# An eight-core transformer layer: the first feed-forward matrix split into a part of the inputs and a routed part, the keys' way through HBM halved, and a new order of all engines

## The chip, the cores and the metric

The kernel runs as one program on all 8 cores of one Trainium2 chip (cores 0 to 3 are one die, 4 to 7 the other). Each core computes 8 of the 64 batch rows, without exchange between cores. The metric is the device time of the slowest core, in microseconds.

## The reference, cut to what matters

Each batch row has 64 tokens of 256 features (`x`) and 256 context tokens. A layer has three parts, each added to its input: cross attention from the tokens to the context, causal self attention, and a feed-forward with routed low-rank terms. The last part, shortened:

```python
xn = layernorm(x)
g = softmax(xn @ gate_w.T + gate_b)            # 8 experts
top, idx = top_k(g, 2)
base = xn @ wi.T + bi                          # 256 -> 1024
for k in range(2):                             # both chosen experts
    za = xn @ lora_A[idx_k].T                  # 256 -> 16
    h_k = relu(base + za @ lora_B[idx_k].T)    # 16 -> 1024
    y_k = h_k @ wo.T + bo
out = x + (top_1 + top_2) * (y_1 + y_2)
```

Here `base` does not depend on the routing; only the term with `lora_B` does. Both experts are weighted with the sum of the two gate values, so the kernel adds their ReLU results ahead of `wo`.

## The kernel before, in words

A core works on 4 units (`u` = 0 to 3) of 2 batch rows, which fill the 128 partitions with 2 x 64 tokens. Steps whose names begin with `x_` are cross attention, `a_` self attention, `f_` feed-forward; the first number behind a name is the unit. Each engine runs its own list of steps, written out in `ORDER`, and steps of different units are interleaved: while unit 3 is in cross attention, unit 2 is in self attention and unit 1 in its feed-forward. An engine takes its steps strictly in that order, and each step begins with the semaphore waits it needs, so that a step that waits holds up everything behind it on its engine. All DMAs are issued by SyncE (`sp`), in its own order, under the same rule.

**Keys and queries through HBM.** Cross attention has 16 heads of 16 features. `x_scores.u.m` multiplies two of 16 tiles (2 batch rows x 8 pairs of heads), with 96 stacked rows of keys (`kst`), 96 of queries (`qst`) and 32 mask rows (from row 96 on) as one contraction. From unit 1 on the stacking is done by DMAs: `stack_k_out` writes the split keys `kT` to `k_hbm` (L480), `stack_k_in` reads them back regrouped into `kst` (L470, two DMAs of 512 and 256 KB), `stack_q_out` and `stack_q_in` do so for queries (L490, L470: 256 and 128 KB), and `stack_mask` (L464) fills the mask rows, 256 KB. The three that write `kst` and `qst` wait until all 8 score steps of the unit before are done, because the buffers are single.

**PSUM.** There are eight banks: `ps_s` (scores), `ps_t` (turned probabilities), `ps_o` (outputs of attention), `ps_p` (two, projections), `ps_a` (two, self attention), `ps_f` (feed-forward). In unit 3, which has no next unit beside it, some steps use other banks.

**Feed-forward of a unit** on TensorE: `f_turn` (L949) transposes the normalised input, `f_z` multiplies it with `lora_A` and the gate, then the routing is computed by ScalarE and VectorE (`f_logits`, `f_exp`, `f_route`), and `f_turn_z` (L967) transposes the routed terms `zr`. `f_first.u.n`, for each half n of the 1024 features, is one matmul for the bias (L983), 24 f16 matmuls for `base` and 12 for the first expert's term, all in `mm3` (L583 to L585); `f_relu` copies it out through ReLU on ScalarE (L1224), `f_second` adds 12 matmuls for the difference to the second expert, VectorE adds its ReLU (L1552), and `f_y` (L1014) multiplies by `wo`. `f_final` (L1560) finishes the output, `store` sends it.

**Matmuls that fill.** `warm_up` (L598) and the 14 steps `keep_warm` (L606, four 128x512 matmuls each into `ps_o`) produce nothing that is used.

Of the kernel before, what the change touches and what calls it, by code (L numbers as in the profile page):

```python
# [1746 lines left out]
```

## Time and profile before

| what | us |
|---|---|
| median of 3 runs | 241.14 |
| the runs | 240.5, 269.12, 241.14 |
| the profiled execution | 240.5 |
| its span, core 6 (slowest) | 238.7 |
| spans of cores 0 to 7 | 238.4, 235.8, 234.8, 238.0, 238.4, 237.3, 238.7, 236.7 |
| TensorE busy, core 6 | 222.5 |
| VectorE, ScalarE, GpSimd busy | 146.9, 130.6, 70.4 |

The span runs from the first to the last instruction of a core. Busy time of TensorE is the union of its matmuls with their drain, so two matmuls that overlap count once. The whole execution is 1.8 us longer than the span of its slowest core.

### The profile page before, as it was taken

The numbers are of one execution on the slowest core, as the hardware profiler recorded it, in microseconds if no ns is written. First come the engines' busy times: TensorE is split into PE (matmuls) and PEld (weight loads), VectorE is DVE, ScalarE is ACT, GpSimd is POOL, SyncE is SP. The second block draws the span as 40 slices with busy tenths as digits, with TensorE's granted clock in tenths as the row PEclk, the third lists the DMA queues.
The fourth block names the chain that finished last, engine by engine and source line by source line (L and its number), as shares of the span: only waits on it lengthen the run. The fifth ranks groups of instructions, "written<-read, shape, count | busy, mean of one in ns | idle before, by whom it ended". The sixth has DMA issues, their size and how long they took to land.

```text
span 238.7 us, 5274 instructions; the slowest of 8 cores (234.8 to 238.7 us)
## 1 busy us (share of the span) xinstructions
PE 222.5 (93%) x2057; PEld 152.2 (64%) x2057; DVE 146.9 (62%) x429; ACT 130.6 (55%) x342; POOL 70.4 (29%) x93
## 2 busy tenths in 40 slices
PE   0799998699999999999998999999999999998999
PEld 0266646476457654588786757876677856776495
DVE  0238473373467769469968966689955589624521
ACT  2037987268897257876944897357564055310120
POOL 5211145040799313437100241630246500101000
PEclk9999999979999999999999999999999999999999
DMA  5789918999501276001191000000000000000000
GB/s 96 239 190 256 355 50 215 302 183 376 187 20 49 74 200 238 4 1 44 49 250 39 0 0 4 3 25 3 0 3 0 0 25 4 0 3 22 0 3 22
DMA packets 14153, 21.08 MB, mean 88 GB/s; under 512 B 1024, under 2 KB 10928, under 8 KB 14128
## 3 DMA queue, kind: packets, MB, share of 16 engines
q1 hardware_dynamic: 14128, 20.74, 30.7%
q8 instruction: 16, 0.26, 0.5%
q14 instruction: 9, 0.07, 0.1%
HBM read 16.79 MB, written 2.90 MB: 82 GB/s over the span
## 4 chain that ended last, share of the span: by engine, by line
PE 71%; DVE 12%; ACT 5%; POOL 5%; issue 4%; DMA 3%; SPq 1%; DVEq 0%; POOLq 0%
PE ps_a L939 6%; PE ps_p L651 5%; PE ps_p L835 4%; PE ps_f L1014 4%; PE ps_t L753 4%; PE ps_p L639 4%; PE ps_p L848 4%; PE ps_o L606 3%; PE ps_p L864 3%; DMA ctxT<-in_ctxT 3%; PE ps_f L583 3%; PE ps_o L773 3%; PE ps_f L585 2%; PE ps_f L584 2%; PE ps_s L737 2%
## 5 line engine op out<-in xcount | busy, mean ns | idle before, releaser
L1100 ACT ACTIVATE S<-S,x_nmx 128x256 f32<-128x256 f32 x64 | 32.2, 506 | 12.3 <-DVE x_nmx L1351 11.9
L1351 DVE CUSTOM_DVE_ANT_0 S<-ps_s,bias 128x256 f32<-128x256 f32 x64 | 25.0, 420 | 20.4 <-PE ps_s L737 12.3
L1666 POOL TENSOR_TENSOR a_len<-a_len,half 128x8 f32<-128x8 f32 x16 | 27.9, 1746 | 1.3
L1116 ACT ACTIVATE pT<-ps_t 128x512 f32<-128x512 f32 x32 | 18.9, 592 | 10.5 <-PE ps_t L753 10.4
L753 PE MATMUL ps_t<-ident,S 128*128 128x128 f32 x128 | 20.1, 281 | 1.6 <-ACT pT L1116 1.0
L753 PEld LDWEIGHTS ps_t<-ident,S 128*128 128x128 f32 x128 | 14.8, 143 | 6.5 <-ACT S L1100 3.5
L639 PE MATMUL ps_p<-ctxT,wk 128*128 128x512 f32 x32 | 17.5, 676 | 1.2 <-DMA ctxT<-in_ctxT 1.2
L737 PE MATMUL ps_s<-kst,qst 128*128 128x256 f16 x64 | 12.7, 282 | 3.0 <-issue 3.0
L651 PE MATMUL ps_p<-wv,ctxT 128*128 128x256 f32 x64 | 15.3, 384 | 0.0
L1639 POOL TENSOR_SCALAR a_rs<-a_mv 128x1 f32<-128x1 f32 x8 | 1.8, 225 | 44.9 <-DVE a_mv L1292 44.9
L939 PE MATMUL ps_a<-a_wo,aoT 128*128 128x256 f32 x64 | 14.6, 381 | 0.2 <-DVE aoT L1467 0.2
L939 PEld LDWEIGHTS ps_a<-a_wo,aoT 128*128 128x128 f32 x64 | 11.9, 190 | 2.8 <-issue 1.0
L606 PE MATMUL ps_o<-qT 128*128 128x512 f16 x56 | 13.6, 379 | 0.0
L864 PE MATMUL ps_p<-a_wv,aT 128*128 128x512 f32 x28 | 13.4, 599 | 0.0
L835 PE MATMUL ps_p<-a_wk,aT 128*128 128x512 f32 x28 | 13.3, 599 | 0.0
L848 PE MATMUL ps_p<-a_wq,a_nT 128*128 128x512 f32 x28 | 13.3, 596 | 0.0
L651 PEld LDWEIGHTS ps_p<-wv,ctxT 128*128 128x128 f32 x64 | 11.7, 190 | 1.8 <-issue 0.5
L1100 ACT ACTIVATION_READ_ACCUMULATOR S<-S,x_nmx 128x1 f32 x64 | 12.5, 195 | 0.0
L1672 POOL TENSOR_TENSOR aN<-aS,a_sum 128x128 f32<-128x128 f32 x4 | 3.7, 935 | 28.2 <-DVE a_sum L1458 28.2
L1413 DVE TENSOR_REDUCE a_len<-a_work 128x8 f32<-128x512 f32 x16 | 10.7, 677 | 2.0 <-ACT a_work L1159 1.9
L1073 ACT ACTIVATE kT<-ps_p 128x512 f16<-128x512 f32 x8 | 4.8, 594 | 12.9 <-PE ps_p L639 12.9
L583 PE MATMUL ps_f<-zT,f_loraB 128*128 128x128 f16 x56 | 11.2, 219 | 0.1
(248 smaller groups left out, 543.8 us busy)
## 6 DMA issues: line engine op xcount, KB each, us to landing
ctxT<-in_ctxT SPq DMA_DIRECT2D x4, 512.0 KB, 9.3
k_hbm<-kT SPq DMA_DIRECT2D x3, 512.0 KB, 3.7
kst<-k_hbm SPq DMA_DIRECT2D x3, 512.0 KB, 6.7
kst<-negm SPq DMA_DIRECT2D x4, 256.0 KB, 3.5
bias<-table SPq DMA_DIRECT2D x4, 256.0 KB, 7.9
stage<-in_f_wiT SPq DMA_DIRECT2D x1, 1024.0 KB, 10.6
a_wo<-in_a_wo SPq DMA_DIRECT2D x1, 1024.0 KB, 13.0
a_wq<-in_a_wq SPq DMA_DIRECT2D x1, 1024.0 KB, 9.1
```

The costliest lines, as they stand in the source:

```text
L606: mm(ps_o[:], qT[:, 0, 0, 0].rearrange("p h q -> p (h q)"), qT[:].rearrange("p k g b h q -> p (k g b h q)")[:, 0:512], start=True, stop=True)
L639: last = mm(ps_p[1 - g][:], wk[:, c, g * P:(g + 1) * P], ctxT[:, u % 2, c, :], start=(c == 0), stop=(c == KD - 1))
L651: last = mm(ps_p[1 - n][:, j * D:(j + 1) * D], ctxT[:, u % 2, c, t * P:(t + 1) * P], wv[:, c, :], start=(c == 0), stop=(c == KD - 1))
L753: last = turn(ps_t[:, (t % 2 * 2 + c) * P:(t % 2 * 2 + c + 1) * P], S[:, t % S_BUFS, c * P:(c + 1) * P], ident[:])
L835: last = mm(ps_proj(u, "k", n)[:], aT[:, c, :], a_wk[:, c, n * 512:(n + 1) * 512], start=(c == 0), stop=(c == KD - 1))
L848: last = mm(ps_proj(u, "q", n)[:], a_nT[:, c, :], a_wq[:, c, n * 512:(n + 1) * 512], start=(c == 0), stop=(c == KD - 1))
L864: last = mm(ps_proj(u, "v", n)[:], aT[:, c, :], a_wv[:, c, n * 512:(n + 1) * 512], start=(c == 0), stop=(c == KD - 1))
L939: mm(ps_a[1][:, 0:D], aoT[:, c, :], a_wo[:, c, :], start=(c == 0), stop=False)
L1100: go(S[:, t % S_BUFS, :], S[:, t % S_BUFS, :], ACT.Exp, bias=x_nmx[:, t:t + 1], scale=-1.0, accum_out=x_sum[:, t:t + 1]).then_inc(sem["exp ...
L1116: go(pT[:, first:first + 2].rearrange("p t c m -> p (t c m)"), ps_t[:], ACT.Copy)\
L1351: nc.vector.tensor_tensor_reduce(out=S[:, t % S_BUFS, :], in0=ps_s[:, t % 2 * TK:(t % 2 + 1) * TK], in1=bias[:, pair, :], scale=-1.0, scal ...
L1666: tt(ln, ln, half[:, 0:8], ALU.pow).then_inc(sem["a_len"], 1)
```

## The change

**The first feed-forward matrix in two steps.** `f_first` becomes `f_base` (bias and 24 matmuls) and `f_lora` (12). In units 0 to 2 they follow each other in one bank, nearly always directly. In unit 3 `f_turn`, `f_z` and `f_turn_z` use `ps_p[1]`, the halves' hidden sums use `ps_p[0]` and `ps_s`, and both `f_base.3` steps stand ahead of `f_turn_z.3`.

**Keys and mask in halves.** `stack_mask`, `stack_k_out` and `stack_k_in` take a half g (pairs 4g to 4g + 3), with semaphores of their own. Half 0 waits for six of the eight score steps of the unit before, half 1 for all. TensorE waits for half 0 at `x_scores.u.0` and for half 1 at `x_scores.u.2`. The queries stay whole and wait for all eight.

**The order** of every engine is new. Both lists of SyncE and the last part of TensorE's are shown.

```diff
-    piece.0 load_ident load_rel load_ctx.0 load.0 piece.3 piece.1 piece.2 store_table load.1 load_ctx.1
-    stack_mask.0 gather_bias.0 load_pack gather_bias.1 piece.9 load_pick piece.7 load_nullv stack_q_out.1
-    stack_k_out.1 stack_mask.1 stack_q_in.1 stack_k_in.1 piece.4 piece.5 piece.8 piece.10 piece.6 load.2
-    load_alibi load_ctx.2 load_ctx.3 stack_mask.2 stack_q_out.2 load.3 stack_k_out.2 stack_q_in.2 stack_k_in.2
-    load_f_wo stack_q_out.3 stack_k_out.3 stack_mask.3 stack_q_in.3 stack_k_in.3 store.0 store.1 store.2 store.3
+    piece.0 load_rel load_ctx.0 load.0 load_ident load_nullv piece.2 piece.1 store_table load.1 stack_mask.0.1
+    stack_mask.0.0 load_pack gather_bias.0 gather_bias.1 load_pick load_ctx.1 piece.9 piece.7 stack_q_out.1
+    stack_mask.1.0 stack_k_out.1.0 stack_k_out.1.1 stack_q_in.1 stack_k_in.1.0 piece.3 stack_k_in.1.1
+    stack_mask.1.1 piece.5 piece.4 load.2 piece.6 piece.8 load_ctx.2 piece.10 stack_mask.2.1 load_alibi
+    stack_mask.2.0 stack_k_out.2.0 stack_q_out.2 stack_k_in.2.0 stack_q_in.2 stack_k_out.2.1 load.3
+    stack_k_in.2.1 load_ctx.3 load_f_wo stack_k_out.3.0 stack_q_out.3 stack_mask.3.0 stack_k_in.3.0
+    stack_k_out.3.1 stack_mask.3.1 stack_q_in.3 stack_k_in.3.1 store.0 store.1 store.2 store.3
```

(`piece.3` is `wo`, 4 to 6 are `a_wq`, `a_wk`, `a_wv`, 7 is `a_wo`, 8 `f_zw`, 9 `f_wi`, 10 `f_loraB`.)

```diff
 # TensorE, around the first and second boundary between units
-    x_scores.0.7 x_pv.0.1 x_pv.0.2 x_turn_probs.0.6 x_turn_inv.0 x_turn_probs.0.7 x_v.1.0
-    x_pv.0.3 x_spread_inv.0 x_v.1.1 null_turn x_scores.1.0 x_out.0 x_scores.1.1 x_turn_probs.1.0 x_scores.1.2
-    null_project x_turn_probs.1.1 x_scores.1.3 a_turn.0.0
+    x_scores.0.7 x_turn_probs.0.6 x_v.1.0 x_turn_probs.0.7
+    x_turn_inv.0 x_pv.0.2 x_pv.0.3 x_spread_inv.0 x_v.1.1 x_scores.1.0 x_out.0 x_scores.1.1 x_turn_probs.1.0
+    null_project a_turn.0.0 x_turn_probs.1.1 x_scores.1.2
...
+    x_scores.2.7 f_z.0 x_v.3.0 x_turn_probs.2.6 a_scores.1.0 x_turn_inv.2 x_v.3.1
+    x_turn_probs.2.7 x_scores.3.0 f_turn_z.0 x_pv.2.2 x_spread_inv.2 x_pv.2.3 x_scores.3.1 f_base.0.0 f_lora.0.0
...
 # TensorE, from f_y.1 on
-    a_out.2 f_y.1 a_turn_kq.3.0.0 f_turn.2 a_v.3.0 a_turn_kq.3.0.1 f_z.2 a_turn_kq.3.1.0 a_turn_kq.3.1.1 a_v.3.1
-    a_scores.3.0 keep_warm.0 f_turn_z.2 keep_warm.1 a_scores.3.1 f_first.2.0 keep_warm.2 f_second.2.0
-    keep_warm.3 a_turn_probs.3.0 f_first.2.1 a_turn_probs.3.1 a_turn_nulls.3 f_second.2.1 a_pv.3 keep_warm.4
-    a_out.3 f_y.2 f_turn.3 keep_warm.5 f_z.3 keep_warm.6 keep_warm.7 keep_warm.8 keep_warm.9 f_turn_z.3
-    keep_warm.10 f_first.3.0 f_first.3.1 f_second.3.0 f_second.3.1 f_y.3 keep_warm.11 keep_warm.12 keep_warm.13
+    f_y.1 a_turn_kq.3.0.0 f_turn.2 keep_warm.0 a_turn_kq.3.1.0 f_z.2 a_turn_kq.3.0.1 a_turn_kq.3.1.1 a_v.3.1
+    a_scores.3.0 keep_warm.1 f_turn_z.2 keep_warm.2 a_scores.3.1 f_base.2.0 f_lora.2.0 keep_warm.3 f_second.2.0
+    keep_warm.4 a_turn_probs.3.0 f_base.2.1 a_turn_probs.3.1 f_lora.2.1 a_turn_nulls.3 keep_warm.5 a_pv.3
+    f_second.2.1 a_out.3 f_y.2 f_turn.3 keep_warm.6 keep_warm.7 f_z.3 keep_warm.8 f_base.3.1 f_base.3.0
+    f_turn_z.3 keep_warm.9 f_lora.3.0 f_lora.3.1 f_second.3.0 f_second.3.1 f_y.3 keep_warm.10 keep_warm.11
+    keep_warm.12 keep_warm.13
```

`a_v.3.0` moves from behind `f_turn.2` to ahead of `f_base.1.1`. On ScalarE `null_values` moves from behind `x_copy_inv.0` to ahead of `x_exp.0.4`. On VectorE `make_id16` (which waits for the identity) moves behind `setup_table`, and `f_final.2` keeps its place between `f_norm.3` and `f_split_turned.3`.

```diff
+        def ps_r(u):
+            return ps_p[1] if u == LAST else ps_f
         def ps_h(u, n):
-            return ps_s if u == LAST and n == 1 else ps_f
+            return (ps_p[0], ps_s)[n] if u == LAST else ps_f
...
+            def half_free(u, g):
+                if seen(u - 1):
+                    sp.wait_ge(sem["scores_done"], at("scores_done", u - 1, XTILES // 2 - 2 + 2 * g))
-            def stack_k_in(u):
-                sp.wait_ge(sem["scores_done"], at("scores_done", u - 1, XTILES // 2))
-                sp.wait_ge(sem["k_out"], at("k_out", u - 1, 16))
-                get(kst[0:32], k_hbm, 0, "k_stacked")
-                get(kst[32:96], k_hbm, 0, "k_stacked")
+            def stack_k_in(u, g):
+                half_free(u, g)
+                sp.wait_ge(sem[f"k_out{g}"], at(f"k_out{g}", u - 1, 16))
+                for to, first in ((kst[0:32], 0), (kst[32:96], 0)):
+                    sp.dma_start(to[:, QUAD * g:QUAD * (g + 1)].rearrange("p r n m -> p (r n m)"),
+                                 k_hbm.ap()[g].rearrange("k (r f) n -> (k r) (f n)", f=4)[first:first + to.shape[0]])\
+                        .then_inc(sem[f"k_stacked{g}"], 16)
...
             def f_turn(u):
                 pe.wait_ge(sem["f_normed"], at("f_normed", u, 1))
-                if seen(u - 1):
+                if u == LAST:
+                    pe.wait_ge(sem["av_copied"], at("av_copied", u, 4))
+                elif seen(u - 1):
                     pe.wait_ge(sem["y_sum"], at("y_sum", u - 1, 1))
...
-            def f_first(u, n):
+            def f_base(u, n):
...
+                if u == LAST:
+                    pe.wait_ge(sem["f_turned_copied"], at("f_turned_copied", u, 2))
+                    if n == 0:
+                        pe.wait_ge(sem["a_squared"], at("a_squared", u, 4))
+                    else:
+                        pe.wait_ge(sem["aq_spread"], at("aq_spread", u, 2))
+                elif n == 0:
                     pe.wait_ge(sem["z_turned_copied"], at("z_turned_copied", u, 2))
...
+            def f_lora(u, n):
+                if n == 0:
+                    pe.wait_ge(sem["z_turned_copied"], at("z_turned_copied", u, 2))
+                for j in range(4):
+                    f = (4 * n + j) * P
                     last = mm3(ps_h(u, n)[:, j * P:(j + 1) * P], lambda k: f_loraB[:, k, f:f + P],
                                lambda k: zT[:, k, 0, :], False, False, skip_group_check=True)
                 last.then_inc(sem["hid_first"], 1)
```

## Rows read from the trace of the kernel before

**Rows 1.** Page, part 1: busy us of each engine, share of the span, instructions.

```profile
PE 222.5 (93%) x2057; PEld 152.2 (64%) x2057; DVE 146.9 (62%) x429; ACT 130.6 (55%) x342; POOL 70.4 (29%) x93
```

**Rows 2.** Spans and clocks, by core.

```profile
core 3: 238.0 us, clock 1.000
...
core 6: 238.7 us, clock 0.993
```

**Rows 3.** Windows, core 6: length; PE, PEld, DVE, ACT, POOL busy; PEclk, DMA share, GB/s.

```profile
44.00:46.00 2.00, 0.77 (x4) 0.30 (x3) 0.59 (x2) 0.00 (x0) 0.00 (x0) 1.00 0.98 395
...
48.00:50.00 2.00, 1.83 (x9) 1.25 (x8) 1.61 (x7) 2.00 (x8) 0.08 (x1) 0.50 1.08 219
...
50.00:52.00 2.00, 2.00 (x8) 1.65 (x8) 1.79 (x5) 1.38 (x6) 1.75 (x3) 0.67 1.05 158
```

**Rows 4.** Chain of waits, core 6: start, length, what.

```profile
44.77 1.84 issue
...
126.91 1.11 issue
```

**Rows 5.** Chain of waits, core 3.

```profile
44.12 1.81 PE ps_p L651 x8
...
46.07 1.41 issue
...
126.52 0.75 issue
```

**Rows 6.** Timeline, SyncE's queue, core 6: start, length, queue, line, operation.

```profile
36.64 0.64 SPq L464 DMA_DIRECT2D kst<-negm  x1
...
37.38 1.39 SPq L470 DMA_DIRECT2D qst<-q_hbm  x2
...
43.11 1.05 SPq L514 DMA_DIRECT2D a_wv<-in_a_wkv  x1
...
48.34 0.35 SPq L444 DMA_DIRECT2D x_ld<-in_x  x1
```

**Rows 7.** DMA issues, core 6: count, size of each, median us to landing.

```profile
k_hbm<-kT SPq DMA_DIRECT2D x3, 512.0 KB, 3.7
...
a_wv<-in_a_wkv SPq DMA_DIRECT2D x1, 1024.0 KB, 17.3
...
q_hbm<-qT SPq DMA_DIRECT2D x6, 128.0 KB, 1.8
...
qst<-q_hbm SPq DMA_DIRECT2D x3, 128.0 KB, 4.6
```

**Rows 8.** Timeline, core 6, TensorE, start to unit 1.

```profile
12.31 0.63 PE L666 MATMUL ps_f<-ident,x_n 128*128 128x128 f32 x2
...
44.55 0.21 PE L613 MATMUL ps_a<-ident,pack 32*64 32x32 f32 x1
...
66.61 1.98 PE L864 MATMUL ps_p<-a_wv,aT 128*128 128x512 f32 x4
```

**Rows 9.** Timeline, core 6, unit 3's feed-forward.

```profile
218.56 0.41 PE L949 MATMUL ps_f<-ident,f_n 128*128 128x128 f32 x2 [0.61 <-DVE f_out L1560]
...
220.27 3.62 PE L606 MATMUL ps_o<-qT 128*128 128x512 f16 x16
...
224.34 0.44 PE L967 MATMUL ps_f<-ident,zr 128*128 128x128 f32 x2 [0.46 <-DVE zr L1546]
...
225.72 0.39 PE L983 MATMUL ps_f<-pack,f_bis 128*128 128x512 f16 x1
...
227.95 0.38 PE L983 MATMUL ps_s<-pack,f_bis 128*128 128x512 f16 x1
...
228.15 0.60 ACT L1224 ACTIVATE hT<-ps_f 128x512 f32<-128x512 f32 x1 [2.95 <-PE ps_f L585]
...
231.89 3.69 PE L1014 MATMUL ps_t<-f_wo,hT 128*128 128x256 f32 x16
...
235.41 2.75 PE L606 MATMUL ps_o<-qT 128*128 128x512 f16 x12
```

More of the change, by code:

```diff
@@ L76 @@
-    x_v.2.1 a_turn_kq.0.1.1 a_turn.1.0 a_scores.0.0 a_turn.1.1 a_k.1.0 a_scores.0.1 a_k.1.1 a_q.1.0 x_scores.2.0
-    a_q.1.1 a_turn_probs.0.0 a_v.1.0 x_scores.2.1 a_v.1.1 a_turn_probs.0.1 x_scores.2.2 x_turn_probs.2.0
-    a_turn_nulls.0 x_k.3.0 a_pv.0 x_turn_probs.2.1 x_turn.3 x_scores.2.3 a_out.0 x_turn_probs.2.2 x_scores.2.4
-    x_q.3 x_v.3.0 f_turn.0 x_turn_probs.2.3 x_pv.2.0 x_scores.2.5 x_turn_probs.2.4 a_turn_kq.1.0.0 f_z.0
-    x_scores.2.6 x_k.3.1 a_turn_kq.1.0.1 x_scores.2.7 a_turn_kq.1.1.0 x_turn_probs.2.5 x_pv.2.1 a_turn_kq.1.1.1
@@ L86 @@
-    x_scores.3.7 x_pv.3.1 a_turn_kq.2.0.0 x_turn_probs.3.6 f_turn.1 a_v.2.0 f_z.1 a_turn_kq.2.0.1
-    a_turn_kq.2.1.0 x_turn_inv.3 x_turn_probs.3.7 x_pv.3.2 a_turn_kq.2.1.1 x_pv.3.3 x_spread_inv.3 a_v.2.1
-    f_turn_z.1 a_scores.2.0 x_out.3 f_first.1.0 a_scores.2.1 a_turn.3.0 f_second.1.0 a_k.3.0 a_k.3.1
-    a_turn_probs.2.0 a_turn.3.1 f_first.1.1 a_turn_probs.2.1 a_q.3.0 a_turn_nulls.2 f_second.1.1 a_pv.2 a_q.3.1
-    a_out.2 f_y.1 a_turn_kq.3.0.0 f_turn.2 a_v.3.0 a_turn_kq.3.0.1 f_z.2 a_turn_kq.3.1.0 a_turn_kq.3.1.1 a_v.3.1
@@ new lines @@
+    a_turn_probs.0.0 x_k.3.0 a_turn_probs.0.1 a_turn_nulls.0 x_scores.2.3 x_turn_probs.2.1 x_turn.3 a_pv.0 x_q.3
+    a_out.0 x_scores.2.4 x_turn_probs.2.2 x_k.3.1 a_turn_kq.1.0.0 x_turn_probs.2.3 x_scores.2.5 f_turn.0
+    a_turn_kq.1.0.1 x_pv.2.0 a_turn_kq.1.1.0 x_turn_probs.2.4 x_scores.2.6 x_pv.2.1 a_turn_kq.1.1.1
+    x_turn_probs.2.5 x_scores.2.7 f_z.0 x_v.3.0 x_turn_probs.2.6 a_scores.1.0 x_turn_inv.2 x_v.3.1
+    x_turn_probs.2.7 x_scores.3.0 f_turn_z.0 x_pv.2.2 x_spread_inv.2 x_pv.2.3 x_scores.3.1 f_base.0.0 f_lora.0.0
@@ new lines @@
+    x_out.2 x_scores.3.2 x_turn_probs.3.0 f_second.0.0 a_scores.1.1 x_turn_probs.3.1 x_scores.3.3 f_base.0.1
+    a_turn.2.0 f_lora.0.1 x_turn_probs.3.2 a_k.2.0 a_turn.2.1 x_pv.3.0 f_second.0.1 x_turn_probs.3.3
+    x_scores.3.4 a_turn_probs.1.0 a_k.2.1 x_scores.3.5 x_turn_probs.3.4 a_turn_probs.1.1 a_q.2.0 a_turn_nulls.1
+    x_scores.3.6 a_q.2.1 a_pv.1 x_pv.3.1 x_turn_probs.3.5 x_scores.3.7 a_out.1 f_y.0 a_turn_kq.2.0.0
+    a_turn_kq.2.0.1 x_turn_probs.3.6 x_pv.3.2 f_turn.1 x_turn_probs.3.7 a_turn_kq.2.1.0 x_turn_inv.3 f_z.1
@@ L1022, in _ @@
                          a_turn_probs=a_turn_probs, a_turn_nulls=a_turn_nulls, a_pv=a_pv, a_out=a_out,
-                         f_turn=f_turn, f_z=f_z, f_turn_z=f_turn_z, f_first=f_first, f_second=f_second,
+                         f_turn=f_turn, f_z=f_z, f_turn_z=f_turn_z, f_base=f_base, f_lora=f_lora, f_second=f_second,
                          f_y=f_y)
```

220 lines of the change are left out of this document (110 added, 110 removed).

## The prediction

> **What bounds the kernel now.** I began with the engines' busy shares and the cores' spans: TensorE is busy 93% of the span, DVE 62%, ACT 55% [rows 1], and the slowest core, 6, takes 238.7 us where core 3 takes 238.0 [rows 2]. That 93% holds 66 matmuls that compute nothing (ten in `warm_up`, four in each of 14 `keep_warm` steps), so I read TensorE's instructions in order of time and asked, for each step of its written order, how long the next one came after it. From 47 us to 214 us the steps stand nearly back to back. Four places are left.
>
> First, the head of unit 1. In the chain of waits `x_scores.1.0` comes after 1.84 us of nothing, and `x_scores.3.0` after 1.11 us [rows 4]; on core 3 these are 1.41 and 0.75 us [rows 5]. SyncE's queue says why: mask, queries and keys of the next unit are sent for only when the last scores of the unit before are done, the mask at 36.64 and the queries at 37.38 us, with the keys behind [rows 6].
>
> Second, the clock. On core 6 the granted clock is 1.00 in the window with the idle time, then 0.50 and 0.67 in the two from 48 to 52 us [rows 3]: 2.4 GHz falls to 1.2. The loss is (0.50 + 0.33) x 2 us = 1.7 us. Core 3's mean clock is 1.000 [rows 2]; it is late for another reason, a later start: its `x_v.1.1` ends at 44.12 + 1.81 = 45.93 [rows 5], where core 6 is past it at 44.55 [rows 8].
>
> Third, the end. After `f_y.2` everything is one chain through unit 3's feed-forward [rows 9], with `keep_warm` filling the holes.
>
> Fourth, the last three `keep_warm` steps: twelve matmuls from 235.41, 2.75 us long, end at 238.16, 0.54 us ahead of the span's end [rows 9]. They end after the final DVE work, so they set the end.
>
> **The change part by part**, on core 6 and core 3; the profiled execution took 240.5 us, 1.8 us more than its span, and 0.6 less than the median of 241.14.
>
> *Start.* `load_ident` goes behind the first context, which is issued one place earlier; an issue of one DMA takes SyncE 0.35 us and more [rows 6]. TensorE's next stop, `x_turn.0`, needs the normalised input and starts at 12.31 [rows 8]; the identity now arrives behind `x_ld`, and DVE converts it first. I take -0.3 us. Bounds: -0.5, and +2.0 if the bias gathers, now behind the 384 KB pack but no longer behind the 512 KB context, arrive that much later (they are small pieces and scores wait for them).
>
> *Halved keys and mask, first boundary.* The scores run batch row 0 then 1, so key half 0 is free after pair 5 and half 1 after pair 7; half 0 of the mask leaves early. `x_scores.1.0` then needs queries and one key half, 384 + 384 KB, where it needed 1408 KB. If bytes set the time, (46.60 - 36.64) x 768/1408 = 5.4 us puts them in at 42.1; if one landing does (4.6 us for a query transfer, the keys some 1.5 us behind), at about 44. TensorE comes there at 44.55 [rows 8] and the 0.2 us of its last small step, less the start's gain, so the wait goes: -1.8 on core 6, -1.4 on core 3 (bounds 0 and these). With it goes the fall of the clock that follows: -1.7 on core 6, nothing on core 3. SyncE issues three more DMAs a boundary at 0.3 to 0.7 us each [rows 6]; they stand behind the queries and are wanted two score steps later. By the Trainium skill, "DMA: Bandwidth & Descriptors", "Anatomy of one DMA", a DMA costs about 2.0 us fixed beside its bytes, which speaks against halving. The row shows a whole 128 KB transfer in 1.8 us and 512 KB in 3.7 [rows 7], so the measurement decides for less. Were the 2.0 us paid in series by mask and queries at the second boundary, the sum would end 1.3 us higher, at 236.6 us.
>
> *Second boundary.* The queries still wait for the last scores, then for half a mask to be issued, and land 4.6 us after their issue: about 6.2 us after those scores. The new order puts 5.8 us of matmuls there (`x_v.3.0` and `x_v.3.1` at 1.8 each [rows 5], the rest turns, `f_z.0` and `a_scores`). A wait of 0.5 us is left: -0.6 on core 6, -0.4 on core 3. Bounds -1.1 and +0.7.
>
> *New order elsewhere.* Now `x_v.1.0` stands in the hole at unit 0's end and `null_project` covers unit 1's first exponentials. `null_values`, a long ScalarE copy, moves from that hole into unit 0's exponentials. Against a hole filled stand the order's other moves. I take -0.9; bounds -2.5 and +1.5, since some hundred waits of about 0.1 us are shuffled and I can't follow them all; 0.9 is an estimate, half of the 1.8 us hole ahead of `x_scores.1.0`, nearer to the packed end because the steps that fill holes can be named.
>
> *`a_v.3.0` and a fill step.* `a_v.3.0` (1.72 us without its drain) moves ahead of `f_y.1`: neutral, TensorE is full in both places. Its place is taken by `keep_warm.0`; ahead of `f_y.2` there are now six fill steps where there were five, and one is 0.86 us (three take 2.75 us less 0.17 of drain [rows 9]). Moved copies ahead of `a_pv.3` give 0.3 back: +0.6. Bounds 0 and +0.9.
>
> *The split, units 0 to 2.* The same 37 matmuls in the same bank; nothing.
>
> *The split, unit 3.* Between the end of `f_z.3` and `f_turn_z.3` lie 224.34 - 220.27 = 4.07 us of routing with four fill steps in them [rows 9]. One fill step and both bases replace these. `f_first.3.0` takes 227.95 - 225.72 = 2.23 us [rows 9]; its 512-wide bias matmul is 0.21 of it, leaving 36 at 0.056, so a base (the bias and 24) is 1.56, a routed term (12) 0.67, and the fill is 0.86 + 3.12 = 3.98: it fits into 4.07. After the routing 2 x 0.67 remains of 4.46; the 1.71 us from the end of `f_first.3.1` to `f_y.3` (231.89 - 230.18) stay. But the first ReLU (0.60 [rows 9]) had 2.23 of matmuls over it and now 0.67: +0.2. Net -2.9. `f_turn.3` in its own bank no longer waits for `f_final.2` (0.61 idle [rows 9]), but two fill steps stand ahead of `f_z.3` where one stood, and DVE still does `f_final.2` first: -0.1. Behind `f_y.3` there are four fill steps for three: +0.9. The tail gives -2.1; bounds -3.0 and -1.0. If the bases didn't fit, up to 1 us comes back.
>
> *Sum.* Core 6: -0.3 - 1.8 - 1.7 - 0.6 - 0.9 + 0.6 - 2.1 = -6.8, span 231.9. Core 3: -0.3 - 1.4 - 0.4 - 0.9 + 0.6 - 2.1 = -4.5, span 233.5. The slowest sets the time, so 233.5 + 1.8 = **235.3 us**, 5.8 under the median.
>
> **The rivals.**
>
> *The waits are only handed on.* ACT and DVE, full in unit 0, are late where the keys were; the idle time and the clock's fall stay, and order gains 0.5 instead of 0.9. Core 6: -0.3 - 0.5 + 0.6 - 2.1 = -2.3, 236.4 + 1.8 = 238.2 us. For it: ScalarE is 55% busy over the span though it has little left to do after unit 3's exponentials, so it is fuller than that early on [rows 1]. Against: `x_scores.1.0` needs nothing of unit 1 from ScalarE but the inverse sums, copied before. Chance 0.25.
>
> *The order packs better.* -2.5 instead of -0.9: 233.7 us. Chance 0.17.
>
> *The weights become late: slower.* `load.2` now stands ahead of `a_wv` on SyncE, and it waits for `x1_ready.0`; it went out at 48.34, where `a_wv` went at 43.11 [rows 6] and took 17.3 us to land [rows 7], at 60.4, for a use at 66.61 [rows 8]. Issued at 48 it would land at 65.3 while TensorE, with two waits gone, wants it near 61.9 (66.61 less 0.3, 1.8, 1.7 and 0.9 of the sum): 3.4 us of idle time, a fall of the clock (1.7), and `a_wk` and `a_wq`, now behind `wo` and wanted 4 to 5 us earlier, add 0.7 and a second fall: 235.3 + 7.5 = 242.8 us. Against: `f_zw` and `f_loraB` (648 KB) now come behind it, and its 17.3 us was time in the line, not its own. Slower than 241.14 from a landing of `a_wv` about 4.5 us after TensorE wants it. Chance 0.10.
>
> **How the numbers follow.** Forecast 0.48, the rest as above. 2% is 4.8 us: under 236.3 is faster, over 246.0 slower, and this is about what a measurement of this kernel can tell from no change. Faster: most of the forecast (0.39) and all of the better packing (0.17) make 0.56. Slower by over 2% takes half of the weights' case: 0.05. Within: 0.39. The range runs from the better packing with its start at -0.5 and tail at -3.0, 232.6, to the handed-on wait and 0.6 us of order lost, 238.8.
>
> **What would show it.** `x_scores.1.0` follows `x_v.1.1` with no idle time, and no core shows a clock of 0.50 there; the idle time ahead of `x_scores.3.0` is 0.5 us or less; L1014 for unit 3 starts about 3.3 us after the first f_loraB matmul of unit 3, and the span ends 7.7 us after it. Wrong would be a wait of TensorE on `a_wk`, `a_wq` or `a_wv`, a `bias` wait of DVE over 1 us, or `f_turn_z.3` waiting for the bases rather than for DVE's `zr`.

## The result, and the profile after

The changed kernel takes **237.8 us** (median; 237.3 to 238.4) where the kernel before takes 240.8 beside it: a ratio of **0.989** with a 95% interval of 0.984 to 0.994. It is faster, by 3.0 us and 1.1%, and 5.8 us were forecast. The time lies inside the range, but the size of the gain does not follow from the steps as they were priced.

The spans come first: two columns, span and mean granted clock of each core, answering to [rows 2].

```profile
core 0: 235.8 us, clock 0.993
core 1: 233.3 us, clock 0.993
core 2: 235.6 us, clock 0.993
core 3: 231.9 us, clock 0.993
core 4: 235.7 us, clock 0.993
core 5: 232.3 us, clock 1.000
core 6: 234.3 us, clock 1.000
core 7: 230.8 us, clock 1.000
```

Two things are to be seen. The cores lie 5.0 us apart, and before it was 3.9; the metric takes the worst of them. And five cores lost some clock, where four had before. The page's part 1 shows the same amount of work as [rows 1]:

```profile
PE 221.4 (94%) x2057; PEld 153.3 (65%) x2057; DVE 148.1 (63%) x429; ACT 130.9 (55%) x342; POOL 70.4 (30%) x93
```

So the waits have to be asked. TensorE's waits on core 0, the slowest (who waits, for what, total us, times, longest); the first and third row are the start of the program:

```profile
PE ps_s L604 <- DMA hT<-in_rel: 4.5, 1, 4.5
PE ps_s L753 <- issue: 2.4, 1, 2.4
PE ps_p L652 <- DMA ctxT<-in_ctxT: 2.4, 1, 2.4
PE ps_s L753 <- DMA qst<-q_hbm: 1.5, 1, 1.5
PE ps_o L819 <- DMA wo<-in_woT: 1.0, 1, 1.0
PE ps_f L596 <- DVE fT L1351: 0.6, 1, 0.6
```

`x_scores.1.0` (L753) still waits 2.4 us for its data; "issue" means that the view names no releaser. Behind it a wait stands that the kernel before did not have: `x_out.0` for `wo`, 1.0 us. `x_scores.3.0` waits 1.5 us for the queries, and `f_z.2` (L596) 0.6 us for VectorE. SyncE's queue of core 0 shows where `wo` went (start, duration of the issue):

```profile
36.41 1.24 SPq L481 DMA_DIRECT2D qst<-q_hbm  x2
37.75 0.96 SPq L509 DMA_DIRECT2D kst<-k_hbm  x2
38.75 0.59 SPq L527 DMA_DIRECT2D wo<-in_woT  x1
39.44 0.96 SPq L509 DMA_DIRECT2D kst<-k_hbm  x2
```

It is issued between the key halves, where before it was sixth on SyncE's list, and lands 8.16 us later. The chain of waits goes through it (start, duration):

```profile
38.75 8.16 DMA wo<-in_woT
46.91 0.14 issue
47.04 1.11 PE ps_o L819 x4
```

What `x_scores.1.0` itself waits for is key half 0, and not the queries. The DMAs of core 0 from 31 to 42 us (count, size of each, median us from issue to landing; the first row holds the second DMA of either key half):

```profile
kst<-k_hbm SPq DMA_DIRECT2D x2, 256.0 KB, 7.6
...
qst<-q_hbm SPq DMA_DIRECT2D x1, 128.0 KB, 4.4
```

The queries are there at 41.45. The second DMA of half 0, issued at 38.16, lands at 45.54, and `x_scores.1.0` starts at 45.63.

Busy time by windows of 2 us, core 0 (TensorE, weight load, DVE, ACT, POOL, granted clock, DMA share, GB/s), answering to [rows 3]:

```profile
44.00:46.00 2.00, 0.37 (x2) 0.13 (x2) 0.00 (x0) 0.00 (x0) 0.00 (x0) 1.00 1.09 281
46.00:48.00 2.00, 0.97 (x6) 0.79 (x6) 0.78 (x4) 1.49 (x5) 0.00 (x0) 1.00 1.01 324
48.00:50.00 2.00, 2.00 (x9) 1.85 (x8) 1.40 (x5) 0.39 (x2) 0.53 (x2) 0.50 0.96 342
50.00:52.00 2.00, 2.00 (x7) 1.60 (x6) 1.71 (x4) 0.88 (x4) 1.30 (x2) 0.65 0.95 352
52.00:54.00 2.00, 2.00 (x12) 1.72 (x12) 0.97 (x3) 0.99 (x3) 1.33 (x3) 1.00 1.08 265
```

TensorE is busy 0.37 and 0.97 of 2 us each, and then the clock is granted at 0.50 (1.2 GHz) and 0.65, as on core 6 before. The end is another matter. TensorE's timeline there (start, duration), answering to [rows 9]:

```profile
217.46 0.38 PE L967 MATMUL ps_p<-ident,f_n 128*128 128x128 f32 x2
217.68 1.89 PE L619 MATMUL ps_o<-qT 128*128 128x512 f16 x8
219.40 0.22 PE L596 MATMUL ps_p<-f_zw,fT 128*128 128x136 f16 x1
...
220.62 0.38 PE L1005 MATMUL ps_s<-pack,f_bis 128*128 128x512 f16 x1
...
223.84 0.44 PE L985 MATMUL ps_p<-ident,zr 128*128 128x128 f32 x2
...
228.46 0.89 PE L1043 MATMUL ps_t<-f_wo,hT 128*128 128x256 f32 x3 [0.21 <-DVE hT L1581]
```

Both bases run from 220.62 and are over when the routing releases `f_turn_z.3` at 223.84; `f_y.3` follows at 228.46.

To put the gain into places I read the start of five steps from TensorE's timeline on all cores. Each cell is the mean of eight cores, in brackets the least and the most.

| stretch (start to start) | before | after | old order, halves, new end (`halves_tail_nf`) |
|---|---|---|---|
| program to `x_scores.0.7` | 35.7 (34.7-37.5) | 35.5 (34.7-36.4) | 35.7 (35.0-36.4) |
| to `x_scores.1.1` | 11.4 (10.8-12.0) | 10.8 (8.8-12.2) | 9.8 (9.8-9.8) |
| to `a_k.0.0` | 8.4 (7.9-9.2) | 7.0 (7.0-7.0) | 8.1 (8.1-8.4) |
| to `f_y.2` | 157.4 (156.6-159.5) | 158.6 (157.9-159.3) | 156.3 (156.3-156.4) |
| to `f_y.3` | 17.56 | 14.46 | 14.47 |

The marks are the same steps in every column, but not always with the same work between them. Up to `x_scores.1.1`, and again up to `f_y.2`, both orders have done the same steps, but for one fill step of 0.86 us ahead of `f_y.2` in the changed kernel. Ahead of `x_scores.0.7` the new order does `x_pv.0.1` and `null_turn` more, some 0.7 us; ahead of `a_k.0.0` it does `x_turn_probs.1.2`, `x_scores.1.3`, `x_scores.1.4` and `x_pv.1.0` less, some 1.5 us (both from the starts of these steps in TensorE's timelines). So rows 1 and 2 are to be read together, with means of 47.1, 46.3 and 45.5 us, and rows 3 and 4 too, with 165.8, 165.6 and 164.5. The changed kernel has a small saving in the first pair and almost none in the second, and the last row has all that was forecast for it.

### The profile page after: what moved, and what is told of

It is laid out like the page before. It is cut to its first block, busy times and chain, and to the rows that moved or that the text cites. A ratio compares the mean times of both kernels' runs of the same rounds, so it can differ in the third digit from the quotient of the medians.

```text
span 235.8 us, 5303 instructions; the slowest of 8 cores (230.8 to 235.8 us)
## 1 busy us (share of the span) xinstructions
PE 221.4 (94%) x2057; PEld 153.3 (65%) x2057; DVE 148.1 (63%) x429; ACT 130.9 (55%) x342; POOL 70.4 (30%) x93
## 4 chain that ended last, share of the span: by engine, by line
PE 77%; DMA 8%; POOL 6%; DVE 3%; SPq 3%; issue 2%; ACT 1%; POOLq 0%; ACTq 0%
PE ps_p L652 6%; PE ps_p L851 5%; PE ps_p L880 5%; PE ps_t L769 5%; PE ps_o L619 4%; PE ps_p L864 4%; POOL a_len L1696 4%; DMA wo<-in_woT 3%; PE ps_a L955 3%; PE ps_p L664 3%; PE ps_f L1043 3%; PE ps_s L753 3%; PE ps_o L789 3%; DMA ctxT<-in_ctxT 3%; PE ps_f L596 2%; PE ps_f L597 2%
## 5 line engine op out<-in xcount | busy, mean ns | idle before, releaser
L1696 POOL TENSOR_TENSOR a_len<-a_len,half 128x8 f32<-128x8 f32 x16 | 27.2, 1697 | 1.3
L652 PE MATMUL ps_p<-ctxT,wk 128*128 128x512 f32 x32 | 18.1, 695 | 2.4 <-DMA ctxT<-in_ctxT 2.4
L753 PE MATMUL ps_s<-kst,qst 128*128 128x256 f16 x64 | 12.5, 277 | 3.8 <-issue 2.4
L652 PEld LDWEIGHTS ps_p<-ctxT,wk 128*128 128x128 f32 x32 | 6.4, 222 | 8.6 <-issue 8.6
L753 PEld LDWEIGHTS ps_s<-kst,qst 128*128 128x128 f16 x64 | 5.8, 98 | 9.0 <-issue 7.8
```

Source lines behind the costliest of these rows:

```text
L652: last = mm(ps_p[1 - g][:], wk[:, c, g * P:(g + 1) * P], ctxT[:, u % 2, c, :], start=(c == 0), stop=(c == KD - 1))
L753: last = mm(ps_s[:, t % 2 * TK:(t % 2 + 1) * TK], qst[:, pair, b, :], kst[:, pair, b, :], start=True, stop=True)
L1696: tt(ln, ln, half[:, 0:8], ALU.pow).then_inc(sem["a_len"], 1)
```

## The experiments

Eighteen kernels ran. A ratio is always to the kernel before, run beside it, with its 95% interval. The changed kernel's own is 0.989, and once more, word for word and at the time of the later ones (`after_again`), 0.987 [0.980, 0.994].

> The changed kernel itself once more, word for word, beside the three kernels that follow, because the halves and the tail were timed at another time than it was. Theory A (its ratio is a property of the kernel): 0.985 to 0.993 again, with x_scores.1.0 or x_out.0 waiting on every core and a granted clock of 0.50 behind on some. Theory B (one lucky or unlucky execution chose the picture): a ratio outside of this, or cores without any wait there.

**Part by part.** The end alone (`tail_only`: old order, keys whole), the keys in the old order (`halves_only`), and the changed kernel with the split undone in unit 3 (`base_late`). `halves_only` is not the keys alone: it has the changed kernel's own banks for unit 3 too, as `tail_only` and `base_late` have.

```diff
 # tail_only, halves_tail: TensorE, end of the old order
-f_turn.3 keep_warm f_z.3 keep_warm keep_warm keep_warm keep_warm f_turn_z.3 keep_warm f_first.3.0 f_first.3.1
+f_turn.3 keep_warm keep_warm f_z.3 keep_warm f_base.3.1 f_base.3.0 f_turn_z.3 keep_warm f_lora.3.0 f_lora.3.1
 # halves_only, halves_tail: SyncE, in the old order
-stack_q_out.1 stack_k_out.1 stack_mask.1 stack_q_in.1 stack_k_in.1
+stack_q_out.1 stack_mask.1.0 stack_k_out.1.0 stack_k_out.1.1 stack_q_in.1 stack_k_in.1.0 stack_k_in.1.1 stack_mask.1.1
```

> The kernel before with the split of the first feed-forward matrix alone: its own banks and both bases ahead of the turn of the routed terms in unit 3, nothing else. Theory A (the split gives all of the gain, the rest of the change nets nothing): f_y.2 to the end 24.4 us before, 21.8 here, so 2.5 us under the kernel before, about 238.3 us at a median of 240.8. Theory B (the new order and the halves give part): about 1 us, 239.8.

> The kernel before with keys and mask in halves, all orders but SyncE's as before, the output weights of cross attention early. SyncE: half of the mask ahead of the keys' way out, and key half 0 ahead of the queries in unit 3 only. Theory A (the queries, which leave after the last scores and land 4 to 5 us later, set x_scores.1.0 as before): the wait ahead of x_scores.1.0 stays at 1.5 us or more and the time is within 0.5 us of the kernel before. Theory B (bytes in flight set it): the wait falls under 0.5 us, the clock does not fall behind it, and the time is 2 us lower.

> The changed kernel with the split undone in unit 3: four fill steps stand where one and the two bases stood, and each base stands beside its routed term behind the routing. Theory A: it loses 3.1 us, all of the change's gain, and comes out at the kernel before, 240.9 us. Theory B: it keeps some gain and loses 1.5 us at most, 239.3 us.

Measured: `tail_only` 0.989 [0.982, 0.996], `halves_only` **0.982** [0.977, 0.987], `base_late` 0.998 [0.994, 1.002]. The end is worth 2.7 us in the old order; in the new one its bases are worth 2.2, with the banks left in, and in `base_late` the last stretch of the table is 17.14. `halves_only` gives 4.2 us. Of these 0.8 are the banks', by the last stretch (16.74 against 17.56), so some 3.4 are left for the halves, as much as the whole change. TensorE is in step on all eight cores at `x_scores.1.0` (2.05 us after `x_v.1.1` starts), all clocks are 1.000, and the table's fourth row is 156.3 to 156.4 us on every core. Row 2 is 9.8 on every core, where core 6 had 11.7: the forecast of the first boundary, -1.8, was right for the old order.

**Do they add?** (`halves_tail`, both with the old order.)

> The old orders of all engines, with the halved keys and mask (halves in SyncE's old place, wo early as before) and the changed end (bases of unit 3 under the routing, own banks). Only the new order of the changed kernel is missing. Theory A (the two parts add up and the new order costs): keys in halves gave 0.9816 and the tail alone 0.9889 of the kernel before, so the two together give -4.2 - 2.5 = -6.7 to -5.9, 233.9 to 234.7 us, ratio 0.972 to 0.976. Theory B (both parts shorten the same thing, such as the disturbed clock of single cores): 236.0 to 236.5 us, like the halves alone. Under A the changed kernel's new order costs about 3 us.

0.976 [0.969, 0.984], 5.7 us: they add, if the banks that both parts hold are counted once (4.2 + 2.7 - 0.8 = 6.1). Only the new order is missing from it, and the changed kernel has 0.989. So the new order costs about 3 us, where -0.9 stood in the sum.

**The weight `wo`.** `wo_early` sends `piece.3` ahead of `piece.2` in the changed kernel; `wo_late` puts it between the key halves of the best kernel of the old order.

> The changed kernel with the 256 KB of cross attention's output weights sent for at the start, between the null values and the query weights. Theory A (the weights' late landing is a wait of its own): the wait of x_out.0, 0.3 to 2.1 us by core, goes; x_scores.1.0 waits somewhat less for the bytes ahead of it; the fall of the clock stays where x_scores.1.0 still waits over 2 us. Time 1 us lower, 236.8 us. Theory B (the wait moves to the next transfer): unchanged, 237.8.

> halves_tail_nf (old order, keys in halves, changed end, no fill steps behind f_y.3; ratio 0.9683) with one thing of the new order put in: wo is sent between unit 1's key halves instead of third among the loads. Theory A (wo's place alone brings back waits and the fall of the clock): x_out.0 waits 0.3 to 2.1 us for wo as in the changed kernel, some cores fall to a granted clock of 0.50 behind it, and the ratio rises by 0.4 to 1.2% to 0.972 to 0.980. Theory B (wo is covered when TensorE comes 1.2 us later after the last scores): no wait, 0.968 again.

`wo_early`: 0.983 [0.977, 0.989], the wait of L819 gone on all cores, all clocks 1.000. The waits are shown gone; the 0.006 of the ratio is no more than the intervals. `wo_late`: 0.972 [0.966, 0.977] against 0.968 of the same kernel without it. There L817 waits 0.4 and 0.5 us on two cores, and on two others another weight has been pushed back, as this row of core 6 shows:

```profile
PE ps_p L849 <- DMA a_wk<-in_a_wkv: 1.4, 1, 1.4
```

On cores 3 and 4 `x_scores.1.2` waits 1.2 and 0.4 us for the mask's half 1, which stands behind `wo` as well; core 3 is the slowest of this run.

No clock fell to 0.50. The difference of 0.3% is within what these runs tell apart; that `wo` costs more in the new order than in the old one fits the next experiment, but the two prices overlap.

**How much stands over the way of queries and keys.** In these kernels SyncE sends for the whole queries within 0.04 us of the end of unit 0's last scores (36.38 and 36.41 on core 0 above), and for the keys behind them. From the end of `x_scores.0.7` to the start of `x_scores.1.0`, where it doesn't wait, the old order has 8.2 us; the new one has 6.7, in part because it does `x_pv.0.1` and `null_turn` before `x_scores.0.7` rather than behind it. `scores_sooner` puts `x_scores.0.7` ahead of `x_pv.0.1` and `x_turn_probs.0.5`:

```diff
 # scores_sooner: wo_early, TensorE
-x_pv.0.1 x_turn_probs.0.5 x_scores.0.7 x_turn_probs.0.6
+x_scores.0.7 x_pv.0.1 x_turn_probs.0.5 x_turn_probs.0.6
```

> The changed kernel with wo early (wo_early, 0.9828) and x_scores.0.7 one step sooner, ahead of x_pv.0.1 and x_turn_probs.0.5, so that 8 us of matmuls stand between unit 0's last scores and x_scores.1.0 where 6.9 stood. Theory A (the queries leave when the last scores are done and need 7 to 9 us with the keys to be there; the new order had taken 1.2 us of cover away): the waits ahead of x_scores.1.0 (up to 2.1 us) fall below 1 us on all cores. Theory B (x_scores.0.7 itself waits for VectorE there, and the end of it does not move): waits as in wo_early, or a new one ahead of x_scores.0.7. The time should fall by 0.5 us or less, as unit 3's wait stays.

0.976 [0.971, 0.981] against 0.983. TensorE's waits on core 4 at 36 to 48 us, `wo_early`:

```profile
PE ps_s L753 <- issue: 2.1, 1, 2.1
PE ps_t L769 <- ACT pT L1145: 0.6, 1, 0.6
...
```

and `scores_sooner`:

```profile
PE ps_t L768 <- ACT pT L1144: 0.8, 1, 0.8
PE ps_t L768 <- ACT S L1128: 0.4, 1, 0.4
```

The wait ahead of `x_scores.1.0` is gone on all eight cores: row 2 of the table is 9.70 to 9.72 on every one, where `wo_early` has 8.4 to 10.6. That is theory A for the waits. In time nothing is shown: 0.007 of the ratio lies within the intervals, in the two profiled executions the slowest cores took 233.3 and 233.4 us, and rows 1 and 2 together are 44.3 and 44.2 us on the mean core. The cover isn't all of it: the second DMA of key half 0 was issued later, 2.4 to 2.7 us behind the last scores for 1.8, and landed 4.4 to 5.5 us after its issue where `wo_early` has 4.2 to 7.1. At 7.1 it would have been late with 8.1 us of cover too. The same from the other side, with `wo` early and the queries in halves, half 0 sent ahead of key half 0 and half 1 behind it:

> The changed kernel with wo loaded early (as in wo_early, 236.44) and the queries in halves too, half 0 waiting for six of eight score steps and sent ahead of the keys. Theory A (the wait that is left at the unit boundaries is for the queries, which wait whole for all scores): the waits ahead of x_scores.1.0 and x_scores.3.0 fall from 0.7 to 2.6 us to below 0.5, and the time to about 235.0. Theory B (SyncE's issues and the landing of some 5 us of each piece set the wait, whatever is in it): two more DMAs per unit move the keys back by 1.3 us and the time stays at 236.4 or rises to 237.

0.974 [0.968, 0.981]. `x_scores.1.0` follows without a wait on all eight cores, and `x_scores.3.0` starts 0.76 us after `x_turn_probs.2.7` on every core, where the changed kernel has 1.0 to 2.1. Two more DMAs a unit moved neither of these waits back: theory A for them. (At the first boundary half 0 left only 0.4 us before the last scores, 35.82 on core 0, since SyncE was held up by the keys' way out; less to land ahead of `x_scores.1.0` did the rest.) What waits now is `a_wk`, behind more DMAs than before, on four cores 0.4 to 2.4 us, and core 5 with the 2.4 is the slowest.

**Is it the idle time that the clock falls behind?** `fill_wait` puts ten matmuls ahead of `x_scores.1.0` and four ahead of `x_out.0`.

> The changed kernel with ten 128x512 matmuls that compute nothing (into a bank that is free there) ahead of x_scores.1.0 and four ahead of x_out.0, in the time in which TensorE waits for the keys, the queries and wo. Theory A (idle time is what the clock's fall follows): no core shows a granted clock of 0.50 or 0.65 between 46 and 54 us, null_project takes 3.45 us everywhere instead of 4.54 on core 0, and the time falls from 237.8 to about 236.7, less up to 0.5 us where the fills outlast the waits. Theory B (the fall has another cause, such as the load on the chip at that moment): the clock falls as before on some cores and the time is 238 or more.

0.993 [0.990, 0.997], not better than the changed kernel. Windows of core 4:

```profile
46.00:48.00 2.00, 2.00 (x14) 1.73 (x13) 1.24 (x4) 1.01 (x4) 0.11 (x1) 1.00 1.03 340
48.00:50.00 2.00, 2.00 (x11) 1.75 (x10) 1.37 (x4) 1.08 (x3) 1.73 (x3) 1.00 0.99 402
...
96.00:98.00 2.00, 2.00 (x8) 1.09 (x7) 0.69 (x1) 1.69 (x6) 1.76 (x3) 0.81 0.00 0
...
104.00:106.00 2.00, 2.00 (x9) 1.71 (x8) 1.50 (x5) 1.96 (x7) 1.68 (x2) 0.81 0.04 8
```

No core falls to 0.50 between 46 and 54 us (five did in the changed kernel), so A is right on the clock there. It is wrong on the time, and for this the trace has three reasons. The first is what the fall costs. From `x_scores.1.1` to `a_k.0.0` `fill_wait` takes 7.0 us, and the changed kernel takes 6.99 to 7.05 on its cores with the fall and without it. With `null_project` there, TensorE then waits for the normalised input anyway, and the slow matmuls hide in front of that wait. Before, where `null_project` and these steps stood otherwise, cores without the fall took 7.95 to 7.96 and those with it 9.0 to 9.2: there it cost 1.1 to 1.3 us. The second is that the fills outlast most of the waits: `x_scores.1.0` starts 8.9 us behind the last scores on every core, where the changed kernel has 6.7 to 9.6. The third has nothing to do with the fills' place: all eight cores read 0.81 for 4 to 14 us from 92 to 94 us on, which no core of the changed kernel's profiled execution does, and rows 3 and 4 together take 167.2 to 168.8 us instead of 164.9 to 166.3. How much each of them costs is not separated.

**`a_v.3.0`** back where it was:

> The changed kernel with a_v.3.0 back behind f_turn.2 (where the kernel before had it) in place of the fill step there, everything else as in the changed kernel. Theory A (the wait of 0.8 us of f_z.2 on DVE's copy and the fill step, with a_v.3.0 moved ahead, cost 1.45 us): 236.4 to 236.8 us. Theory B (a_v.3.0 is only shifted along a full TensorE and the fill lay in time that was idle anyway): 237.6 to 238.0 us.

0.990 [0.981, 0.999]: no gain, theory B. The trace says why. From `f_y.1` to `f_y.2` it takes 28.5 us with `a_v.3.0` inside, the changed kernel 27.75 without, which for the same work is 0.95 more: that much of A is there. But where `a_v.3.0` is taken out, from `a_k.3.0` to `a_q.3.0`, only 0.6 of its 1.72 us is saved (8.1 us instead of 8.7), because `a_turn_probs.2.0` and `a_q.3.0` then wait. In the changed kernel it fills a hole of 1.1 us. The move is worth nothing either way.

**SyncE's list alone** put back under the new compute orders:

> The changed kernel with SyncE's list alone put back to the old order (as in halves_only: wo third among the loads, unit 1's keys without wo between them, the masks where they were); the four compute engines keep the new order. Theory A (what the new order costs lies in SyncE's list): the wait ahead of x_out.0 goes, x_scores.1.0 waits less than 0.5 us, and the time is that of halves_tail, 234 to 235.5. Theory B (it lies in the compute engines' order, which brings TensorE to x_scores.1.0 and x_scores.3.0 earlier after the last scores of the unit before): waits of 0.5 to 2.5 us stay on most cores at both places and the time is 236 to 237, like wo_early.

1.060 [1.054, 1.067], 257 us, which neither theory had. TensorE's waits on core 2:

```profile
PE ps_s L753 <- DMA kst<-k_hbm: 6.6, 1, 6.6
...
PE ps_s L753 <- ACT kst L1124: 5.8, 1, 5.8
PE ps_p L652 <- DMA ctxT<-in_ctxT: 2.5, 1, 2.5
PE ps_p L851 <- DMA a_wk<-in_a_wkv: 1.7, 1, 1.7
```

The chain runs through the load of `null_v`, issued at 19.37 for 5.64 us and landed at 33.58: the old list has it late, and the new compute orders want it early, for ScalarE's `null_values` and TensorE's `null_turn`. `k_hbm` then goes out at 42.72, where it is 32.58 in the changed kernel. The lists of five engines are one object; this run tells nothing of the question it was made for.

**The last four fill steps** left out of the changed kernel (`no_trail`) and of `halves_tail` (`halves_tail_nf`), and one of two fill steps ahead of `f_z.3` left out too (`best`):

> The changed kernel without the four fill steps behind f_y.3. Theory A (sixteen fill matmuls of 3.5 us are TensorE's last work and set the end): the span ends some 0.5 to 1 us earlier, 236.8 to 237.3 us. Theory B (the end is the landing of the last output's store, issued at 233.16 on core 0, and the fills end beside it): within 0.2 us of the changed kernel.

> halves_tail (old order, keys in halves, changed end) without the four fill steps behind f_y.3: the likeliest to beat both kernels. Theory A (fills set the end): 0.5 to 1 us under halves_tail, ratio 0.972 to 0.975. Theory B (the store's landing sets it): ratio 0.976 like halves_tail. Under both it is faster than the changed kernel by over 2 us.

> halves_tail_nf with one fill step instead of two between f_turn.3 and f_z.3. Theory A (VectorE's copy of the turned input is ready 0.4 us before the second fill step ends, so the fill sets f_z.3's start): f_z.3 starts 0.4 us sooner after f_turn.3 and the ratio is 0.966 to 0.968. Theory B (what follows is set by the routing, or the idle time makes the clock fall): no gain, or a granted clock below 1 after 214 us.

`no_trail` 0.983 [0.977, 0.989]; `halves_tail_nf` **0.968** [0.962, 0.975]; `best` 0.969 [0.963, 0.974]. The span ends 6.8 us after the start of `f_y.3` instead of 7.4. These 0.6 us are what the fills cost; `halves_tail`, at 0.976, also had four cores at 0.81 for some 6 us, which took 0.9 to 1.3 us of row 4 there (157.2 to 157.6 for 156.3). In `best`, `f_z.3` starts 1.54 us after `f_turn.3` instead of 1.94, the 0.4 of theory A, too little for the ratio to show. Spans of `halves_tail_nf`:

```profile
core 0: 231.0 us, clock 1.000
core 1: 231.9 us, clock 1.000
core 2: 232.1 us, clock 1.000
core 3: 230.5 us, clock 1.000
core 4: 230.7 us, clock 1.000
core 5: 231.1 us, clock 1.000
core 6: 231.9 us, clock 1.000
core 7: 230.8 us, clock 1.000
```

Eight cores within 1.6 us. Both kernels beat the changed one: 233.9 and 233.7 us. With the 0.6 us of the fills added, the slowest core of `halves_tail_nf` is 3.1 us under that of the changed kernel and the mean core 1.9: more than a third of what the new order costs is that its cores lie further apart.

**What the new order is worth without its faults.**

> The new order with its faults mended all at once: wo early, queries in halves, a_v.3.0 back behind f_turn.2, one fill step instead of two ahead of f_z.3, none behind f_y.3. Theory A (beside these faults the new order gains the 0.9 us that the prediction gave it, above all at the start): 0.963 to 0.968 of before, under halves_tail_nf. Theory B (what it gains at the start goes to waits that depend on when DMAs land, and the slowest of eight cores pays for them): 0.968 to 0.973, and cores spread over more than 2 us where those of halves_tail_nf spread over 1.6.

> new_fixed (new order, its faults mended) with x_scores.0.7 one step sooner and a_wk sent ahead of a_wo and of unit 1's queries (SyncE at about 28 us, where its queue waits for ScalarE), so that the last two weights that TensorE was seen waiting for come earlier. Theory A (the new order loses only by waits on DMAs; without any it is the better one, as its start is about 1 us ahead and unit 3's boundary closes): no wait for a_wk, spread of the cores under 2 us, ratio 0.958 to 0.966, better than halves_tail_nf. Theory B (512 KB more ahead of the queries delay these and the keys, or the order is worth nothing): waits at x_scores.1.0 come back, ratio 0.968 or more.

> best (old order, halves, changed end, 0.9686) with a_wk sent ahead of a_wo and of unit 1's queries in the same way. Theory A (a_wk was late on single cores only, by 0.2 us in best and up to 1.4 in wo_late, so the slowest core gains little): 0.965 to 0.969, no core waits for a_wk. Theory B (it delays queries and keys): waits ahead of x_scores.1.0, which no kernel of the old order with halves had, and 0.970 or more.

`new_fixed` 0.976 [0.967, 0.984], cores from 228.8 to 232.8: theory B for the spread, as the slow ones are those that wait for a DMA, cores 0 and 6 for a weight:

```profile
PE ps_p L853 <- DMA a_wk<-in_a_wkv: 1.7, 1, 1.7
```

Core 3, at 232.0, waits 1.7 us ahead of `x_scores.2.2`, for key half 1 of unit 2. With the weight's wait gone `new_best` has 0.971 [0.966, 0.976] and `best_wk`, the old order with `a_wk` sent early too, 0.972 [0.968, 0.975]. Both expectations of a gain missed: within what these runs tell apart the two orders are equal. Between marks with the same work before them, on the mean core, `new_best` is ahead of `best_wk` by 0.9 us up to `x_scores.1.1` (44.7 against 45.6) and behind by 1.1 from there to `f_y.2` (165.4 against 164.3). Half of the 1.1 is a boundary that nothing so far has looked at, the one between units 1 and 2. The old order takes 26.4 us there from the last scores of one unit to the first of the next, the new one 16.6. In `new_best` five cores wait for the second key half of unit 2 at `x_scores.2.2`, 0.5 us on the mean of all eight and most on core 4, the slowest:

```profile
PE ps_s L755 <- issue: 1.5, 1, 1.5
```

No kernel of the old order has this wait. In `best_wk` core 0 waits 1.1 us ahead of `x_scores.1.0`, which no core of `halves_tail_nf` did.

## Where the prediction went wrong

Against the slowest core of each kernel, 6 before and 0 after, step by step, with the marks taken in pairs as above:

*Start and halved keys, first boundary*, -0.3 and -1.8 on core 6: **the step that failed most.** Up to `x_scores.1.1` core 6 took 47.9 us before and core 0 takes 48.0: +0.1 for -2.1. Two terms of it were wrong. The arrival: "TensorE comes there at 44.55, less the start's gain" took the old order's arrival for the new one's. The new order brings it at 43.3, 6.7 instead of 8.2 us behind the last scores. And the landing: the 4.6 us of a query transfer were taken for the keys. The second DMA of key half 0 landed 4.2 to 7.7 us after its issue, 7.4 on core 0, when the queries had long been there. The trace before had this DMA, then 512 KB, at 5.6 to 7.5 us, 6.9 on core 6. "At about 44" was a fair middle of 41.1 to 45.9, but the slowest core has the late end of it, and nothing of the bound of 0 was kept in the sum. On top comes `wo`, 1.0 us on core 0. I had seen it go between the key halves and asked only what it does to the weights behind it, not who waits for it.

*The clock*, -1.7 on core 6: the fall did not go, yet its price did. Before, the stretch from `x_scores.1.1` to `a_k.0.0` took 9.2 us with the fall and 7.95 without, so the price was 1.3; now it takes 7.0 with and without. Mechanism wrong (I had the fall vanish with the wait), size near by luck.

*Second boundary*, -0.6: a wait of 0.5 us was to be left; 0.4 to 1.5 are, 1.5 on core 0 where core 6 had 1.1 before: +0.4. The queries, whole and behind half a mask, were named as the cause, and `q_halves_wo` agrees.

*New order elsewhere*, -0.9: nothing is left of it. Up to `x_scores.1.1` the new order is worth more than that where no data is waited for: the mean core is there at 44.0 us in `q_halves_wo`, and at 45.5 in `halves_only`. Behind it gives this back; `new_best` against `best_wk` puts the whole at nothing. I named the holes that the order fills and not the ones that it opens, the wait for unit 2's keys among them.

*`a_v.3.0` and a fill step*, +0.6: between `f_y.1` and `f_y.2` it is +1.45 (27.75 + 1.72 - 28.0), since `f_z.2` now waits for VectorE's copy that `a_v.3.0` had covered. `av_back` shows 1.1 us of it returned at the new place, so +0.35 in all. "Neutral, TensorE is full in both places" was false twice, and the errors cancel.

*Split unit 3 and the tail*, -2.1: -2.5, from 17.56 + 6.8 to 14.46 + 7.4 (to the span's end). The bases fit, and `f_y.3` comes 3.25 us after the first `f_loraB` matmul as forecast. The own bank saved 0.8 ahead of `f_turn.3` (3.46 us after `f_y.2`, 4.23 before) where I had it absorbed, the second fill step took 0.4 of it, and the last fill steps cost 0.6, not 0.9.

Sum on these cores: +0.1 up to `x_scores.1.1`, -0.4 from there to `f_y.2` (166.5 to 166.0: the clock -1.3, the second boundary +0.4, `a_v.3.0` +0.35, the order about nothing), -2.5 for the end. That is -2.8, and 2.9 by the spans. The mis-sized terms are the first boundary, +0.1 for -2.1 with the start, and behind it the second boundary and the order, +0.5 for -1.5.

A second mistake lies in the sum itself. It was made for cores 6 and 3, and the 235.3 us is core 3's, as if a core kept its place. Core 3 went from 238.0 to 231.9 us, core 6 from 238.7 to 234.3, and the time was set by core 0. In the four executions of the changed kernel on record the slowest core was 0, 5, 6 and 6. What decides the time is the worst of eight landings, not the landing on a core that was slow once.

The rival "the waits are only handed on" gave 238.2 and is nearest to 237.8, but by another cause: ACT and DVE were not late, data were. The weights' rival named the wrong weight: `a_wv`, `a_wk` and `a_wq` are waited for on no core of the changed kernel; `wo` is on all eight.

The rule weighed at the first boundary did not decide: `halves_only` sends four key DMAs where two were sent, with no wait for them on any core. The rows set against it, 128 KB in 1.8 us and 512 KB in 3.7, are of the way out to HBM; on the way in 256 KB of keys took 4.2 us at the least. The Trainium skill, "DMA: Bandwidth & Descriptors", "Anatomy of one DMA", has its 2.0 us fixed for a DMA from GpSimd's queue, and these come from SyncE's; I had applied it to another path. The trace shows nothing of it paid in series.

What stays open: the split of the new order's 3 us. That the waits for `wo` and for the keys go is shown, each by its own run; what each is worth (0.006 and 0.007 of the ratio) is not, as the intervals are as wide, and in the old order `wo` alone cost only half. Why the second key DMA takes 7.4 us and more on cores 0, 2 and 4 of the changed kernel and at most 5.4 in `halves_tail_nf` was not tried either.

## What to carry to other kernels

When an order is changed together with a transfer, measure the cover again: from the event that lets the transfer go to the moment when its user is ready, in the new order. A transfer moved into a busy stretch of the queue has a user of its own; ask for that one first. On eight cores a wait for a landing costs what the unluckiest core waits, so the cover has to be measured against the latest landing and not against the median. Look at every boundary of this kind: the one between units 1 and 2 had 26.4 us in the old order and needed no thought, and with 16.6 it had a wait. Compare stretches only between marks with the same work before them. And parts that came together should be timed apart: here two of three were worth 2.4% and the third took half of it back.
